# Summing a mixing head's eight slots by halving: the first halving on GpSimd for every head, the last for four heads in one VectorE addition

## The chip, the cores and the metric

The program runs on the 8 cores of one Trainium2 chip. Each core takes two of the 16 sequences and shares nothing with the others. The time is the device time of the slowest core, in microseconds (us). The names of the profile are used for the engines: PE is TensorE's matmul and PEld its weight load, DVE is VectorE, ACT ScalarE, POOL GpSimd, SP SyncE (here it only issues DMAs).

## The reference, cut to what matters

Four layers run one after the other: a gated long convolution (here "mixing"), a mixture of experts, a cross attention and a feed-forward layer. The change lies in the first one alone:

```python
def _L0_xattn_ref(k, v, q, ssm_kernel, D, head_dim):      # k = v = ctx, q = layernorm(x); head_dim 8
    B, HD, L = k.shape                                    # 256 rows are 32 heads of 8; L = 512
    H = HD // head_dim
    k_ = k.reshape(B, H, head_dim, L)
    ...
    kv = jnp.einsum('bhil,bhjl->bijhl', k_, v_)           # all 8 x 8 products of a head's rows
    ...                                                   # y: kv convolved along L with the head's taps
    out = y + kv * D[None, None, None, :, None]
    out = jnp.einsum('bijhl,bhil->bjhl', out, q_)         # weighted by q and summed over i
    ...
x = x + jnp.tanh(g_xattn[0]) * _L0_xattn_ref(ctx_2048, ctx_2048, _layernorm(x, axis=-1), ...)
```

Since k and v are the same, `kv` is symmetric in i and j and only 36 of the 64 products are different. The kernel computes those 36, convolves them, and then weights each with the two entries of q that it meets. What is left is a sum over i, eight terms for each output row j. The change is about how these eight terms ("slots") are added.

## The kernel before, in words

`mix_phase` holds the mixing stage as one block with a list of instructions for each engine, written out by hand. Engines meet only through semaphores: `wait_ge(s, n)` holds an engine's list until `s` has counted n, and `.then_inc(s, 1)` counts when an instruction is done. Position along L is the partition (128 of them, `LB` = 4 blocks), and 32 heads (`MH`) are taken one after the other, in groups of four (`QUAD`).

For a head h:
- SyncE fetches its skewed taps (`mix_skew`, six buffers, 256 KB each; `skew_in`), after the convolution six heads earlier has ended.
- GpSimd makes the products of a whole group (`products(g)`: `mix_kv`, L246 and L248), ScalarE their squares. Products of group g + 2 are made after head 4g + 3.
- TensorE convolves (`convolve(h)`, L390, four matmuls, each in two passes in the profile) into one of four PSUM banks (`mix_psY`; `conv_ok`). It must wait for the gate of head h - 4, which frees the bank (`z_ok`).
- VectorE gates (`gate(h)`): three multiplications of PSUM by `mix_qq` (L486, L488, L491: 256, 192 and 64 elements a partition) into the slots of `mix_z`. That tile is a ring of four heads (`RING`); each has for 4 blocks 8 slots of `SLOTW` = 22 elements, so 704 elements. The gate waits until the ring's place has been read.
- The slots are summed (`sums(h)`), two heads behind the gate (`LAG` = 2). Three of four heads are `halved`: GpSimd first adds slots 0 to 3 to slots 4 to 7 (L286, `mix_zs`, 352 elements; `half_ok`), and VectorE reduces the four that are left with a `tensor_reduce` (L503). The fourth head of a group isn't halved: VectorE reduces its eight slots by itself. Each leaves 88 elements in `mix_o` (`sum_ok`).
- After a group, VectorE folds the wrapped columns of `mix_o` (L507, 96 elements; `fold_ok`), and ScalarE copies it to `mix_oc` (L362; `oc_ok`), which frees this half of `mix_o` for the group after next.

Between heads each list has other work. VectorE: the low parts `gu_lo` after heads 10 to 13 (L537), `r_lo` after 16 (L541), adding the first 16 heads' rows to `x` after 21, their statistics after 22, normalisation (L470, `mix_xn`) after 25. GpSimd: after the heads in `PIECES` one `split` each, a subtraction of 512 elements (L260 to L269: `cr_lo`, `w_lo`), and `roots(2)` after 23 (`mix_rstd`, for which the normalisation waits). TensorE: after head 20 the transposes of `mix_oc` (L402), for which four groups must be copied, and after 27 those of `mix_xn` (L412). When the 32 heads are done TensorE makes the key projections (L437), transposes the second half of `mix_oc` as soon as group 7 is copied, and all engines meet in a barrier before the experts' stage.

The order on VectorE is this loop (an excerpt):

```python
for h in range(MH):
    gate(h)
    if h >= LAG:
        sums(h - LAG)
    if 10 <= h < 10 + LB:
        ...
```

## Time and profile before

| | |
|---|---|
| median of 3 runs | 434.75 us (434.03 to 452.25) |
| the profiled execution | 433.15 us |
| its slowest core (6), first to last instruction | 431.4 us (all cores: 425.2 to 431.4) |
| TensorE matmul busy on core 6 | 360.2 us, 83% |
| VectorE busy | 278.1 us, 64% |
| ScalarE busy | 176.0 us, 41% |
| GpSimd busy | 192.6 us, 45% |

The profiled execution lies 1.75 us above its slowest core's span: what a launch needs around the instructions. All shares are over the whole span, in which four stages with different limits follow each other. The mixing stage is the first 100 us of it. Busy TensorE is not TensorE at its peak, since its matmuls are pipelined and its clock has two levels (granted 1.00 or 0.50 of 2.4 GHz).

### The profile page before, as it was taken

The page shows a single profiled execution, that of the slowest core. Times are in us where ns is not written, and L with a number is a line of the kernel's source. Part 1 is how long each engine was busy: PE and PEld are TensorE (multiplying, and loading weights), DVE is VectorE, ACT ScalarE, POOL GpSimd, SP SyncE. Part 2 cuts the span into 40 slices and gives each one's busy share as a digit, 9 for nine tenths or more (in the row PEclk, how much of TensorE's full clock was granted, in tenths as well). Part 3 has the DMA queues.
Part 4 walks back from the last instruction along what each step waited for, and adds up shares of the span by engine and source line. Part 5 has one row for each costly group of instructions (what it writes and reads, how often), then busy time and mean ns, then how long its engine had stood idle before and what let it go on. Part 6 is the DMA issues. An engine that isn't in the chain of part 4 may idle for free.

```text
span 431.4 us, 5242 instructions; the slowest of 8 cores (425.2 to 431.4 us)
## 1 busy us (share of the span) xinstructions
PE 360.2 (83%) x1692; PEld 249.6 (58%) x1692; DVE 278.1 (64%) x462; ACT 176.0 (41%) x318; POOL 192.6 (45%) x196
## 2 busy tenths in 40 slices
PE   1697777777999999999999819998986989759796
PEld 1586667665888888888887604432332332248585
DVE  4584999987733546271448619885784882886672
ACT  2252311026432342242311415775673777716170
POOL 5467577514802113130311516498382674434821
PEclk9996899688999999999999975598896999978999
DMA  5999896232585362520313564659454431082341
GB/s 145 197 200 243 223 218 112 61 146 74 157 294 183 139 157 89 201 75 0 102 64 120 186 176 147 195 158 272 101 99 100 113 112 40 17 288 60 136 146 50
DMA packets 25541, 60.36 MB, mean 140 GB/s; under 512 B 5340, under 2 KB 5596, under 8 KB 24742
## 3 DMA queue, kind: packets, MB, share of 16 engines
q1 hardware_dynamic: 20122, 44.45, 36.0%
q0 software_dynamic: 3520, 10.75, 10.0%
q10 hardware_dynamic: 1872, 4.82, 3.8%
q8 instruction: 14, 0.23, 0.2%
q14 instruction: 13, 0.11, 0.1%
HBM read 50.49 MB, written 9.08 MB: 138 GB/s over the span
## 4 chain that ended last, share of the span: by engine, by line
PE 59%; DVE 6%; DMA 5%; ACT 2%; SPq 2%; issue 2%; ACTq 0%; DVEq 0%
PE att_psS L1401 7%; PE att_psO L1326 6%; PE moe_psD L768 4%; PE moe_psD L767 4%; PE moe_psD L769 4%; PE att_psB L1367 3%; PE moe_psU L767 3%; PE moe_psG L767 3%; PE moe_psG L768 3%; PE moe_psU L769 3%; PE moe_psG L769 3%; PE moe_psU L768 3%; DMA att_qk<-att_mrow 3%; DVE att_nmax L1440 2%; DMA att_lay<-gu_hi 1%
## 5 line engine op out<-in xcount | busy, mean ns | idle before, releaser
L1440 DVE TENSOR_REDUCE att_nmax<-att_psS 128x1 f32<-128x512 f32 x128 | 79.6, 682 | 26.8 <-PE att_psS L1401 26.3
L1307 ACT ACTIVATE att_pt<-att_psB 128x512 f32<-128x512 f32 x128 | 68.4, 592 | 34.7 <-PE att_psB L1367 24.8
L1401 PE MATMUL att_psS<-att_qk 52*128 52x512 f32 x128 | 55.0, 536 | 12.2 <-DVE att_nmax L1440 10.3
L390 PE MATMUL mix_psY<-mix_kv,mix_skew 128*128 128x288 f32 (+3 forms) x256 | 53.5, 373 | 13.4 <-DMA mix_skew<-taps_pad 10.3
L1367 PE MATMUL att_psB<-att_qk 52*128 52x512 f32 x128 | 56.0, 531 | 7.3 <-DMA att_qk<-att_mrow 5.6
L390 PEld LDWEIGHTS mix_psY<-mix_kv,mix_skew 128*128 128x128 f32 x256 | 47.5, 224 | 19.7 <-issue 12.0
L670 POOL TENSOR_TENSOR moe_hid<-moe_hid,cwb 128x512 f32<-128x512 f32 x12 | 19.0, 1591 | 82.7 <-DVE moe_hid L895 61.8
L1401 PEld LDWEIGHTS att_psS<-att_qk 52*128 52x128 f32 x128 | 25.2, 221 | 47.5 <-DVE att_nmax L1440 27.9
L895 DVE TENSOR_TENSOR moe_hid<-moe_psU,moe_act_g 128x512 f32<-128x512 f32 x15 | 10.4, 691 | 50.7 <-issue 31.6
L1367 PEld LDWEIGHTS att_psB<-att_qk 52*128 52x128 f32 x128 | 23.7, 210 | 20.7 <-ACT att_pt L1307 11.8
L1326 PE MATMUL att_psO<-att_pt,att_va 128*32 128x512 f32 x224 | 32.7, 662 | 0.9 <-ACT att_pt L1307 0.5
L726 ACT ACTIVATE moe_act_g<-moe_psG 128x512 f32<-128x512 f32 x15 | 8.9, 597 | 60.0 <-PE moe_psG L769 60.0
L286 POOL TENSOR_TENSOR mix_zs<-mix_z 128x352 f32<-128x352 f32 x24 | 22.3, 932 | 22.0 <-DVE mix_z L491 22.0
L1527 POOL TENSOR_TENSOR ffn_dn_lo<-ffn_dn_raw,ffn_dn_hi 128x512 fp32r<-128x512 f32 x12 | 19.3, 1641 | 9.1 <-ACT ffn_dn_hi L1547 9.1
L503 DVE TENSOR_REDUCE mix_o<-mix_zs 128x88 f32<-128x352 f32 x24 | 18.0, 754 | 4.1 <-ACT mix_oc L362 4.1
L1664 DVE TENSOR_TENSOR ffn_gu_lo<-ffn_gu_raw,ffn_gu_hi 128x1024 fp32r<-128x1024 f32 x12 | 19.4, 1646 | 0.4 <-ACT ffn_gu_hi L1534 0.3
L768 PE MATMUL moe_psD<-moe_dn_lo,moe_h_hi 128*128 128x512 f32 x48 | 19.2, 399 | 0.0
L767 PE MATMUL moe_psD<-moe_dn_hi,moe_h_hi 128*128 128x512 f32 x48 | 18.9, 394 | 0.0
L486 DVE TENSOR_TENSOR mix_z<-mix_psY,mix_qq 128x256 f32<-128x256 f32 x32 | 13.4, 417 | 8.5 <-PE mix_psY L390 6.7
L769 PE MATMUL moe_psD<-moe_dn_hi,moe_h_lo 128*128 128x512 f32 x48 | 18.8, 392 | 0.0
L362 ACT ACTIVATE mix_oc<-mix_o 128x256 f32<-128x256 f32 x8 | 3.3, 413 | 36.6 <-DVE mix_o L507 36.6
L412 PE MATMUL mix_psQ<-ident,mix_xn 128*128 128x128 f32 x24 | 5.6, 400 | 12.5 <-DVE mix_xn L470 12.5
(284 smaller groups left out, 850.6 us busy)
## 6 DMA issues: line engine op xcount, KB each, us to landing
mix_skew<-taps_pad SPq DMA_DIRECT2D x32, 256.0 KB, 6.1
gu_raw<-in_moe_gu SPq DMA_DIRECT2D x4, 1536.0 KB, 6.9
ffn_gu_raw<-in_ffn_gu POOLq DMA_DIRECT2D x16, 256.0 KB, 4.8
ffn_gu_raw<-in_ffn_gu SPq DMA_DIRECT2D x8, 512.0 KB, 7.7
moe_dn_raw<-in_moe_dn SPq DMA_DIRECT2D x5, 768.0 KB, 5.3
att_qk<-att_lay POOLq DMA_DIRECT2D x16, 208.0 KB, 5.1
att_qk<-att_lay SPq DMA_DIRECT2D x30, 104.0 KB
cwb<-cw_rows SPq DMA_DIRECT2D x12, 256.0 KB
```

The source lines that it names most:

```text
L286: pool.tensor_tensor(zs[:, h % RING], z[:, h % RING, :, 0:4, :], z[:, h % RING, :, 4:8, :], ALU.add).then_inc(half_ok, 1)
L390: mm = pe.matmul(psY[h % 4][:, lag * PAIRS:LB * PAIRS], skew[:, h % SKEWS, lag * P:(lag + 1) * P], kv[:, g % 2, h % QUAD, 0:LB - lag, :].r ...
L767: pe.matmul(o, w_hi, x_hi, start=first, stop=False)
L768: pe.matmul(o, w_hi, x_lo, start=False, stop=False)
L769: return pe.matmul(o, w_lo, x_hi, start=False, stop=last)
L1307: act.activation(pt[:, e % PTS, k, j, :], psB[(8 * e + i) % 3][:], ACT.Exp).then_inc(exp_ok, 1)
L1326: mm = pe.matmul(psOut(g)[2 * HD * h:2 * HD * (h + 1), :], va[:, b, k, h0 + h, :], pt[:, (2 * g + h // 2) % PTS, k, h % 2, :], start=(k == ...
L1367: pe.matmul(psB[n % 3][:], rows_of(j)[:, e % SLOTS, 1, k * P:(k + 1) * P], rows_of(j)[:, e % SLOTS, 0, :], start=True, stop=True).then_inc ...
L1401: pe.matmul(psS[n % 3][:], rows_of(j)[:, u % SLOTS, 0, k * P:(k + 1) * P], rows_of(j)[:, u % SLOTS, 1, :], start=True, stop=True).then_inc ...
L1440: dve.tensor_reduce(nmax[:, u % 2, j, k:k + 1], psS[n % 3][:], AX.X, ALU.max, negate=True).then_inc(max_ok, 1)
L1527: pool.tensor_tensor(part("dn_lo", e)[:, k, :], raw("dn", e)[:, k, :], part("dn_hi", e)[:, k, :], ALU.subtract).then_inc(dnlo_ok, 1)
L1664: dve.tensor_tensor(part("gu_lo", e)[:, k, :], raw("gu", e)[:, k, :], part("gu_hi", e)[:, k, :], ALU.subtract).then_inc(gulo_ok, 1)
```

## The change

The eight slots are added in three halvings. GpSimd makes the first one for all 32 heads instead of for 24 (L281 in the changed kernel, L286 before). VectorE makes the second for each head with a `tensor_tensor` of 176 elements into a new tile `mix_zq` (2 groups x 4 heads x 4 blocks x 2 slots x 22), and the third for the four heads of a group in one `tensor_tensor` of 352 elements (`join_ok`), before the same fold. The ring's places are now always freed by `half_ok`. The wait for ScalarE's copy (`oc_ok`) moves from a group's first sum to the third halving; the first sum waits for the third halving of two groups before.

```diff
-    halved = lambda h: h % 4 != 3
-    halves = [0]
-    for h in range(MH):
-        halves.append(halves[-1] + halved(h))
...
-        o = sb("o", [P, 2, QUAD, LB, SLOTW]); oc = sb("oc", [P, LB, MH, PAIRW])
+        zq = sb("zq", [P, 2, QUAD, LB, 2, SLOTW]); o = sb("o", [P, 2, QUAD, LB, SLOTW]); oc = sb("oc", [P, LB, MH, PAIRW])
...
             for h in range(MH):
-                if halved(h):
-                    pool.wait_ge(z_ok, 3 * (h + 1))
-                    if h >= RING:
-                        pool.wait_ge(sum_ok, h - RING + 1)
-                    pool.tensor_tensor(zs[:, h % RING], z[:, h % RING, :, 0:4, :], z[:, h % RING, :, 4:8, :], ALU.add).then_inc(half_ok, 1)
+                pool.wait_ge(z_ok, 3 * (h + 1))
+                if h >= RING:
+                    pool.wait_ge(sum_ok, h - RING + 1)
+                pool.tensor_tensor(zs[:, h % RING], z[:, h % RING, :, 0:4, :], z[:, h % RING, :, 4:8, :], ALU.add).then_inc(half_ok, 1)
...
-                if h >= RING and halved(h - RING):
-                    dve.wait_ge(half_ok, halves[h - RING + 1])
-                elif h >= RING:
-                    dve.wait_ge(sum_ok, h - RING + 1)
+                if h >= RING:
+                    dve.wait_ge(half_ok, h - RING + 1)
...
             def sums(h):
                 g, i = divmod(h, QUAD)
-                if halved(h):
-                    dve.wait_ge(half_ok, halves[h + 1])
-                else:
-                    dve.wait_ge(z_ok, 3 * (h + 1))
+                dve.wait_ge(half_ok, h + 1)
                 if i == 0 and g >= 2:
-                    dve.wait_ge(oc_ok, g - 1)
-                dve.tensor_reduce(o[:, g % 2, i], (zs if halved(h) else z)[:, h % RING].rearrange("p l s w -> p l w s"), AX.X, ALU.add).then_inc(sum_ok, 1)
+                    dve.wait_ge(join_ok, g - 1)
+                dve.tensor_tensor(zq[:, g % 2, i], zs[:, h % RING, :, 0:2, :], zs[:, h % RING, :, 2:4, :], ALU.add).then_inc(sum_ok, 1)
                 if i == QUAD - 1:
                     dve.wait_ge(sum_ok, h + 1)
+                    if g >= 2:
+                        dve.wait_ge(oc_ok, g - 1)
+                    zz = zq[:, g % 2].rearrange("p h l s w -> p (h l) s w")
+                    dve.tensor_tensor(o[:, g % 2].rearrange("p h l w -> p (h l) w"), zz[:, :, 0], zz[:, :, 1], ALU.add).then_inc(join_ok, 1)
+                    dve.wait_ge(join_ok, g + 1)
                     oo = o[:, g % 2].rearrange("p h l w -> p (h l) w")
                     dve.tensor_tensor(oo[:, :, 0:WRAP * BC], oo[:, :, 0:WRAP * BC], oo[:, :, PAIRW:], ALU.add).then_inc(fold_ok, 1)
```

The lists of TensorE, ScalarE and SyncE keep their order. On VectorE, the end of a group (here gate 17, then the sum of head 15) before:

```order
L486 TENSOR_TENSOR mix_z<-mix_psY,mix_qq 128x4x4x16 [waits half_ok,conv_ok]
L488 TENSOR_TENSOR mix_z<-mix_psY,mix_qq 128x4x3x16
L491 TENSOR_TENSOR mix_z<-mix_psY,mix_qq 128x4x16
L503 TENSOR_REDUCE mix_o<-mix_z 128x88 [waits z_ok]
L507 TENSOR_TENSOR mix_o<-mix_o 128x16x6 [waits sum_ok]
```

and the same place in the changed kernel:

```order
L479 TENSOR_TENSOR mix_z<-mix_psY,mix_qq 128x4x4x16 [waits half_ok,conv_ok]
L481 TENSOR_TENSOR mix_z<-mix_psY,mix_qq 128x4x3x16
L484 TENSOR_TENSOR mix_z<-mix_psY,mix_qq 128x4x16
L493 TENSOR_TENSOR mix_zq<-mix_zs 128x176 [waits half_ok]
L499 TENSOR_TENSOR mix_o<-mix_zq 128x352 [waits oc_ok,sum_ok]
L502 TENSOR_TENSOR mix_o<-mix_o 128x16x6 [waits join_ok]
```

The group's last sum now waits for GpSimd instead of for VectorE's own gate, and one more instruction stands ahead of the fold.

On GpSimd, from the halving of head 22 to those of 24 and beyond, before (`mix_kv` are the products of heads 28 to 31, `mix_rstd` is `roots(2)`):

```order
L286 TENSOR_TENSOR mix_zs<-mix_z 128x352 [waits sum_ok,z_ok]
L246 TENSOR_TENSOR mix_kv<-mix_cT 128x16x48 [waits conv_ok]
L248 TENSOR_TENSOR mix_kv<-mix_cT 128x16x8
L254 TENSOR_TENSOR mix_rstd<-mix_vare,mhalf 128x2 [waits mix_vare_ok]
L286 TENSOR_TENSOR mix_zs<-mix_z 128x352 [waits sum_ok,z_ok]
L269 TENSOR_TENSOR w_lo<-gu_raw,w_hi 128x512 [waits whi_ok]
```

and in the changed kernel (x2 are heads 22 and 23):

```order
L281 TENSOR_TENSOR mix_zs<-mix_z 128x352 [waits sum_ok,z_ok] x2
L242 TENSOR_TENSOR mix_kv<-mix_cT 128x16x48 [waits conv_ok]
L244 TENSOR_TENSOR mix_kv<-mix_cT 128x16x8
L250 TENSOR_TENSOR mix_rstd<-mix_vare,mhalf 128x2 [waits mix_vare_ok]
L281 TENSOR_TENSOR mix_zs<-mix_z 128x352 [waits sum_ok,z_ok]
L265 TENSOR_TENSOR w_lo<-gu_raw,w_hi 128x512 [waits whi_ok]
```

The halving of head 23, which waits for gate 23, now stands ahead of the products and of `mix_rstd`; the same holds for the last head of each group.

## Rows read from the trace of the kernel before

**Rows 1.** Three stretches: length, busy per engine (count), PEclk, DMA share, GB/s.

```profile
core 6: us, PE busy (x) PEld busy (x) DVE busy (x) ACT busy (x) POOL busy (x), PEclk, DMA share, GB/s
...
36.00:56.00 20.00, 16.05 (x66) 13.98 (x67) 13.50 (x27) 6.88 (x11) 10.06 (x10) 0.76 0.92 218
56.00:75.00 19.00, 14.72 (x80) 13.21 (x78) 18.43 (x45) 2.82 (x5) 15.31 (x16) 0.91 0.79 175
75.00:94.00 19.00, 12.72 (x62) 10.97 (x63) 17.56 (x43) 2.58 (x6) 8.77 (x10) 0.81 0.36 118
```

**Rows 2.** TensorE in time order: start, length, instruction, [idle before, what ended it].

```profile
23.40 8.03 PE L390 MATMUL mix_psY<-mix_kv,mix_skew 128*128 128x288 f32 x48
...
36.35 7.06 PE L390 MATMUL mix_psY<-mix_kv,mix_skew 128*128 128x288 f32 x24 [3.20 <-DMA mix_skew<-taps_pad]
...
50.75 4.14 PE L390 MATMUL mix_psY<-mix_kv,mix_skew 128*128 128x288 f32 x24 [0.51 <-DMA mix_skew<-taps_pad]
...
62.52 1.89 PE L402 MATMUL mix_psO<-ident,mix_oc 128*128 128x128 f32 x8 [2.50 <-ACT mix_oc L362]
...
80.55 1.97 PE L412 MATMUL mix_psQ<-ident,mix_xn 128*128 128x128 f32 x8 [3.02 <-DVE mix_xn L470]
```

**Rows 3.** VectorE in time order, gates 17 to 19 and the sums between.

```profile
59.63 0.41 DVE L486 TENSOR_TENSOR mix_z<-mix_psY,mix_qq 128x256 f32<-128x256 f32 x1
...
60.36 1.36 DVE L503 TENSOR_REDUCE mix_o<-mix_z 128x88 f32<-128x704 f32 x1
61.75 0.26 DVE L507 TENSOR_TENSOR mix_o<-mix_o 128x96 f32<-128x96 f32 x1
61.93 0.42 DVE L486 TENSOR_TENSOR mix_z<-mix_psY,mix_qq 128x256 f32<-128x256 f32 x1
...
62.53 0.22 DVE L491 TENSOR_TENSOR mix_z<-mix_psY,mix_qq 128x64 f32<-128x64 f32 x1
62.66 0.76 DVE L503 TENSOR_REDUCE mix_o<-mix_zs 128x88 f32<-128x352 f32 x1
63.34 0.41 DVE L486 TENSOR_TENSOR mix_z<-mix_psY,mix_qq 128x256 f32<-128x256 f32 x1
```

**Rows 4.** Whole span, by tile or line: durations min/median/max ns; waits in us.

```profile
L286 POOL TENSOR_TENSOR mix_zs<-mix_z x24: 920/931/948, 19.3 to 88.9; 128x352 f32<-128x352 f32 x24
L503 DVE TENSOR_REDUCE mix_o<-mix_zs x24: 734/744/827, 23.9 to 90.9; 128x88 f32<-128x352 f32 x24
...
  ACT mix_oc L362: 4.1, 1
...
L507 DVE TENSOR_TENSOR mix_o<-mix_o x8: 257/259/993, 29.8 to 92.9; 128x96 f32<-128x96 f32 x8
...
L246 POOL TENSOR_TENSOR mix_kv<-mix_cT 128x768 f32<-128x768 f32 x7 | 10.7, 1534 | 0.9 <-PE mix_psY L390 0.9
```

**Rows 5.** VectorE in time order: additions and subtractions of two SBUF tensors.

```profile
36.29 0.56 DVE L507 TENSOR_TENSOR mix_o<-mix_o 128x96 f32<-128x96 f32 x1
...
47.02 0.94 DVE L537 TENSOR_TENSOR gu_lo<-gu_raw,gu_hi 128x768 fp32r<-128x768 f32 x1
...
49.26 1.54 DVE L537 TENSOR_TENSOR gu_lo<-gu_raw,gu_hi 128x768 fp32r<-128x768 f32 x1
...
52.90 0.99 DVE L507 TENSOR_TENSOR mix_o<-mix_o 128x96 f32<-128x96 f32 x1
```

**Rows 6.** GpSimd in time order, at the same places.

```profile
34.92 1.81 POOL L286 TENSOR_TENSOR mix_zs<-mix_z 128x352 f32<-128x352 f32 x2
...
47.37 1.73 POOL L266 TENSOR_TENSOR cr_lo<-cwb,cr_hi 128x512 fp32r<-128x512 f32 x1 [3.49 <-ACT cr_hi L365]
49.06 0.93 POOL L286 TENSOR_TENSOR mix_zs<-mix_z 128x352 f32<-128x352 f32 x1
...
52.51 1.26 POOL L266 TENSOR_TENSOR cr_lo<-cwb,cr_hi 128x512 fp32r<-128x512 f32 x1
```

**Rows 7.** VectorE in time order: the last gate's last part and the last fold.

```profile
90.03 0.24 DVE L491 TENSOR_TENSOR mix_z<-mix_psY,mix_qq 128x64 f32<-128x64 f32 x1
...
92.94 0.26 DVE L507 TENSOR_TENSOR mix_o<-mix_o 128x96 f32<-128x96 f32 x1
```

More of the change, by code:

```diff
@@ L180, in mix_phase @@
         xn_ok = sem("mix_xn_ok"); qt_ok = sem("qt_ok"); qq_ok = sem("qq_ok"); kv_ok = sem("kv_ok"); sq_ok = sem("sq_ok"); gu0_in = [sem(f"gu0_in{k}") for k in range(LB)]; conv_ok = sem("conv_ok")
-        z_ok = sem("z_ok"); half_ok = sem("half_ok"); sum_ok = sem("sum_ok"); fold_ok = sem("fold_ok"); oc_ok = sem("oc_ok"); ot_ok = sem("ot_ok")
+        z_ok = sem("z_ok"); half_ok = sem("half_ok"); sum_ok = sem("sum_ok"); join_ok = sem("join_ok"); fold_ok = sem("fold_ok"); oc_ok = sem("oc_ok"); ot_ok = sem("ot_ok")
         x1_ok = sem("x1_ok"); zt_ok = sem("zt_ok"); cr_in = [sem(f"cr_in{b}") for b in range(BC)]; chi_ok = sem("chi_ok"); w_in = sem("w_in"); whi_ok = sem("whi_ok")
```

## The prediction

> **What bounds the kernel now.** I read the busy time by stretch first, then one engine's instructions in time order, then the groups that the change touches. The mixing stage takes the first 100 us. TensorE convolves head after head; VectorE (DVE) gates each result out of PSUM into `z` and sums the eight slots; GpSimd (POOL) adds the two halves of the slots and also prepares the next heads' products and the low parts of split tensors. The changed edits all lie here. In 36 to 56 us nobody is full and TensorE idles for the skewed taps' DMA (3.20 us before 36.35, 0.51 before 50.75) [rows 1, 2]. Head 17's convolution ends at 54.89, but its gate starts at 59.63 [rows 2, 3]: VectorE is 4.7 us late, and from there to 94 us it is the pacer: busy 18.43 of 19.00 and 17.56 of 19.00 us [rows 1]. TensorE's own pauses there end with VectorE's work: 2.50 us before 62.52 for `mix_oc`, 3.02 us before 80.55 for `mix_xn` [rows 2]. After the stage TensorE runs on with little idle, so what the stage loses or gains should reach the end almost whole. I assume one for one.
>
> **What is removed from VectorE.** A reduction of 352 elements costs 0.68 us from its start to the next instruction's (62.66 to 63.34); the 704-element one of every fourth head, whose result the wrap-around fold waits for, 1.39 (60.36 to 61.75); the fold 0.18 [rows 3]. One group of four heads: 3 x 0.68 + 1.39 + 0.18 = 3.61 us.
>
> **What is added.** An addition's price comes from the gate. Its first two parts (256 and 192 elements) take 0.60 us to issue, its third (64) 0.13 [rows 3], so an element costs (0.60 - 2 x 0.13) / (448 - 128) = 1.06 ns and an instruction 0.06. `mix_zq` (176 elements) then costs 0.25 us, and 0.37 where its result is waited for at once (0.15 of latency, as 0.42 for 256 elements has, 0.18 of elements, 0.04 for the semaphore); the join (352) 0.56, the fold 0.18. A group: 3 x 0.25 + 0.37 + 0.56 + 0.18 = 1.86. On paper VectorE saves **1.75 us a group, 14 us in all**. GpSimd gains eight additions of 0.93 [rows 4], 7.4 us.
>
> By the Trainium skill, "VectorE: DVE Perf Modes", section on the perf-mode tiers, a reduction runs at one element per cycle of 0.96 GHz, like a float32 addition. Then 352 elements would cost about 0.43 and a group would save 0.5 us instead of 1.75, which would put my sum some 5 us higher for the four groups that decide. The rows show 1.9 ns per element, and they decide.
>
> **What the saving meets.** The reductions read one SBUF tensor; the new additions read two, and GpSimd reads SBUF at the same time. The trace has such pairs. The fold normally takes 0.26 (eight of them: 257 minimum, 993 maximum) [rows 4]. At 36.29 it took 0.56 and ended 0.12 after GpSimd's pair of halvings (34.92 + 1.81 = 36.73); at 52.90 it took 0.99 and ended 0.12 after `cr_lo` (52.51 + 1.26 = 53.77). The 768-element `gu_lo` at 49.26 took 1.54 and ended 0.81 after the halving of 49.06; 768 x 1.06 ns is 0.81. The other way round, `cr_lo` at 47.37 took 1.73 instead of 1.26, behind `gu_lo` (47.02 to 47.96) [rows 5, 6]. So a two-input addition on VectorE waits for the whole GpSimd instruction that runs, and then does all its elements. The 24 reductions never did: 734 to 827 ns whatever GpSimd ran [rows 4]. **The change swaps an instruction that ignores GpSimd for five a group that take turns with it.**
>
> The Trainium skill, "SBUF — State Buffer", section "Who interferes with whom", has this as a lock on a shared port, held for a full instruction, and names the reduction as never taking part. It speaks against this change; by that rule, with which rows 4 to 6 agree, the 14 us are not to be had.
>
> **Price of one turn.** GpSimd's instructions in a group are now four halvings of 0.93, a product of 1.53 and about 1.5 splits of 1.26 [rows 4, 6]. A VectorE instruction that arrives at random in one of them waits the sum of squares over twice the sum: 8.2 / 14.3 = 0.57 us. Times GpSimd's share of the time: 15.31 / 19 = 0.81 in 56 to 75 us, so 0.46 each; with the added halvings 0.61 in 75 to 94 and 0.60 in 36 to 56, so 0.35 each [rows 1]. The lower end is nothing: the addition is queued right behind the gate's third part, and GpSimd's halving of that head starts only when the gate has ended, so a GpSimd that has caught up is beaten to it. The upper end is a full 0.93.
>
> **The sum, by stretch.**
> - Heads 8 to 17. Two groups: -3.5 of work, +10 x 0.35 = +3.5 of turns. But sum 8 no longer waits for ScalarE's copy (4.1 us of VectorE idle in one piece [rows 4]); it waits for the join of group 0, long done. Gate 11 cannot come before its convolution, at about 42, so of these 4.1 us VectorE can fill two sums, a gate (0.73) and one `gu_lo` (0.87): 2.1. Term -2.1, between 0 and the -4.7 of a VectorE that is no longer late at head 17.
> - 56 to 75 us. GpSimd was busy 15.3; two more halvings 1.9, ten `mix_zq` 1.8 and two to three joins 0.9 of elements make 19.9 us of work that excludes each other, in 19.0: at least +0.9. By random waits: VectorE 18.4 - 2.5 x 1.75 + 12.5 x 0.46 = 19.8, and its 0.6 idle: 20.4, +1.4. Term +1.5 (0.9 to 2).
> - The chain at a group's end. The last `mix_zq`, the join and the fold each wait for the one before, so whatever GpSimd has queued gets in between: a whole 0.93 instead of 0.35 to 0.46, twice a group. Three groups times 2 x 0.5, if GpSimd always has work: 3.0. It has some half of the time: +1.7 (0 to 3.0).
> - Before the turn. GpSimd's order puts the halving of head 23 ahead of the products and of `mix_rstd`, for which the normalisation waits, and for that TensorE: +0.9, or nothing where VectorE is late by itself. I take +0.9, since TensorE idles there already [rows 2].
> - 75 to 94 us otherwise: -2.25 x 1.75 + 11 x 0.35 = 0.
> - The tail. From the last gate's end (90.03 + 0.24) to the last fold's (92.94 + 0.26) it is 2.93 us [rows 7]. After: a halving 0.93 + 0.04, then 0.37 + 0.56 + 0.26 = 2.16. Term -0.8. The two late sums ahead of it fit beside the halving.
> - ScalarE's table, TensorE's and SyncE's lists don't change; the weights' DMA that waits for `gu_lo` may start a few us sooner, among skews that land with time to spare. Nothing. The new wait on `join_ok` (sum 0 of a group, two groups on) is met long before; that on `oc_ok` has moved to the join, behind which the next gate is queued, and ScalarE copies within 0.5 us of the fold. Nothing.
>
> -2.1 + 1.5 + 1.7 + 0.9 - 0.8 = **+1.2 us**. The profiled execution took 433.15, so 434.35; it lies 1.6 below the median of 434.75, on which I forecast **436.0**.
>
> **The rivals.**
> 1. *The turns cost next to nothing*, VectorE always slipping in ahead. Then VectorE needs 2.92 + 1.86 = 4.8 us a group, 1.2 a head, less than TensorE's 8.03 / 6 = 1.34 [rows 2], and TensorE paces: 54.89 + 14 x 1.34 + transposes 1.9 and 2.0 + some 3 of waiting for `mix_xn` = 80.5, and the last gate 0.8 later against 90.27: -9.0, with a little given back by the clock at the half level after pauses: -8.5, **426.2**. For it: the order behind the gate. Against: four of the fold's and the `gu_lo`'s rows. Chance 0.08, half of it beyond 2%. Between it and the forecast (half the turns, 429 to 432): 0.07.
> 2. *Slower: GpSimd becomes the bound.* If it falls two heads behind, the gate itself waits for `half_ok` (the ring has four places), and every one of the five turns is a full 0.93, not 0.46. Place: heads 16 to 27, two such groups in the stretch of 0.81 and two behind it: 4 x 5 x 0.48 x half = +4.8, so +6.0: **440.8**. It decides once GpSimd's work, 15.3 + 1.9, and its own waits pass the stretch's 19.0; it is 1.8 short. Chance 0.17, of it 0.07 beyond 2%.
> 3. *The change does nothing seen*: another core or the clock of the attention stage sets the end, as cores differ by 6 us. 435 +- 1, 0.05, inside the forecast's range.
>
> The forecast with its own range of 431.5 to 439 has 0.63. A range of **431 to 441** leaves out rival 1, some of what lies between, and the far part of rival 2: about 0.2. The edge of 2% is 8.7 us, about what a measurement of this kernel can tell from no change: faster 0.05, same 0.87, slower 0.08.
>
> **What would show it.** In the profile of the changed kernel: `mix_zq` 0.33 us where GpSimd is idle, but a mean of 0.6 to 0.9; the join's mean near 1; GpSimd's halvings no longer all 0.93; VectorE's gate 17 at 57 to 58 us; the last fold at 92 to 95; the expert stage starting within 3 us of where it does now. If `mix_zq` shows 0.33 nearly always, rival 1 holds; if gates show idle time that a halving ended, rival 2. I am wrong if two-input additions on strided slots meet GpSimd otherwise than the contiguous ones of rows 5.

## The result, and the profile after

| | |
|---|---|
| the changed kernel, first measurement | median 454.5 us (452.06 to 455.36, 4 executions) |
| the kernel before, all executions shown beside it | 434.03, 434.75, 452.25, 449.49 us |
| ratio | 1.047 [1.0403, 1.0537]: slower |
| the same two kernels measured again, on a second chip (15) | 437.03 against 435.88 us, ratio 1.006 [1.0022, 1.0098] |
| and again, on a third (7) | 437.03 against 434.86 us, ratio 1.007 [1.0028, 1.0112] |

The forecast was 436.0 us, 431 to 441. The first measurement lies 13.5 us above that range. All four executions of the changed kernel in that first measurement had two to four cores at a lower granted clock (0.83 to 0.86 over the span, where the others have 0.90 to 0.93). The medians are over all executions, while the ratios and their intervals leave out those in which one die lags behind the other; in the first measurement that kept 455.36 and 454.24, held back on both dies alike, beside 434.03 and 434.75. So the 1.047 compares disturbed executions with executions that are 20 us shorter. The kernel before has times of this size too, 452.25 and 449.49; their clocks are not on record.

The spans of the profiled execution, core by core (clock: the mean granted one over the span):

```profile
core 0: 421.7 us, clock 0.926
core 1: 431.6 us, clock 0.912
core 2: 450.5 us, clock 0.843
core 3: 450.6 us, clock 0.845
core 4: 451.5 us, clock 0.843
core 5: 453.0 us, clock 0.843
core 6: 423.8 us, clock 0.923
core 7: 428.7 us, clock 0.920
```

Four cores stand at 450.5 to 453.0 us and four at 421.7 to 431.6, with the same instructions. Where they part is read from one stretch in the expert stage, first core 6, then core 5 (columns as in [rows 1]: length, busy and count of PE, PEld, DVE, ACT and POOL, PEclk, DMA share, GB/s):

```profile
110.00:250.00 140.00, 133.62 (x605) 108.83 (x604) 67.92 (x86) 43.76 (x66) 32.51 (x24) 1.00 0.46 144
```

```profile
110.00:250.00 140.00, 140.00 (x539) 115.91 (x538) 59.91 (x70) 38.02 (x55) 26.39 (x18) 0.81 0.36 116
```

Core 5 has TensorE busy for all of the 140 us and gets through 539 matmuls where core 6 does 605, at a granted clock of 0.81 instead of 1.00 (2.4 GHz). The 0.81 is not an average of the two levels named ahead (1.00 and 0.50): it stands in each of the seven pieces of 20 us that make up this stretch. From its first matmul of experts to its first of attention such a core takes 154 to 155 us; the other four, and all cores of the kernel before, take about 136. That is 19 us, and the change touches nothing there.

The mixing stage is best read from the repeated measurement on the third chip, whose cores were all even (426.8 to 433.3 us, clocks 0.908 to 0.923). Core 6 is the slowest there as it was before, so its rows answer to the rows of before one by one. The three stretches of [rows 1]:

```profile
36.00:56.00 20.00, 14.65 (x65) 12.56 (x66) 19.86 (x35) 6.45 (x11) 15.26 (x14) 0.84 0.90 261
56.00:75.00 19.00, 14.68 (x80) 13.00 (x78) 18.73 (x46) 2.82 (x5) 16.34 (x16) 0.93 0.54 153
75.00:94.00 19.00, 13.33 (x60) 11.11 (x60) 16.00 (x45) 1.96 (x5) 14.51 (x14) 0.82 0.29 106
```

In the first stretch VectorE is busy 19.86 us where it was busy 13.50, for 35 instructions instead of 27: most of the rise is waiting that counts as busy. In the second, where VectorE was full before (18.43 of 19.00), TensorE gets through as much as it did (14.68 against 14.72).

TensorE's pauses, to set against [rows 2] (start, length, instruction, [idle before, what ended it]):

```profile
55.40 5.78 PE L385 MATMUL mix_psY<-mix_kv,mix_skew 128*128 128x288 f32 x24 [3.28 <-DVE mix_z L484]
...
63.30 1.23 PE L397 MATMUL mix_psO<-ident,mix_oc 128*128 128x128 f32 x8 [2.12 <-ACT mix_oc L357]
...
80.47 1.12 PE L407 MATMUL mix_psQ<-ident,mix_xn 128*128 128x128 f32 x4 [3.69 <-DVE mix_xn L465]
```

The first pause is new: before 55.40 TensorE waits 3.28 us for a gate. The two others stand where they stood, at 2.12 instead of 2.50 us and 3.69 instead of 3.02.

The new instructions over the whole span, to set against [rows 4] (durations min/median/max in ns):

```profile
L281 POOL TENSOR_TENSOR mix_zs<-mix_z x32: 913/960/1210, 20.1 to 91.5; 128x352 f32<-128x352 f32 x32
L493 DVE TENSOR_TENSOR mix_zq<-mix_zs x32: 322/338/3141, 24.0 to 92.6; 128x176 f32<-128x176 f32 x32
L499 DVE TENSOR_TENSOR mix_o<-mix_zq x8: 525/1133/1473, 30.0 to 93.0; 128x352 f32<-128x352 f32 x8
L502 DVE TENSOR_TENSOR mix_o<-mix_o x8: 257/258/872, 31.2 to 93.6; 128x96 f32<-128x96 f32 x8
```

A `mix_zq` takes 0.33 us if nothing is in its way, as forecast, but its mean is 0.66 and one took 3.14. The join's median is 1.13 against 0.53 undisturbed. In time order on VectorE, the group's end that [rows 3] shows:

```profile
58.85 0.41 DVE L479 TENSOR_TENSOR mix_z<-mix_psY,mix_qq 128x256 f32<-128x256 f32 x1
...
59.58 1.16 DVE L493 TENSOR_TENSOR mix_zq<-mix_zs 128x176 f32<-128x176 f32 x1
60.77 1.13 DVE L499 TENSOR_TENSOR mix_o<-mix_zq 128x352 f32<-128x352 f32 x1
61.93 0.87 DVE L502 TENSOR_TENSOR mix_o<-mix_o 128x96 f32<-128x96 f32 x1
62.72 0.41 DVE L479 TENSOR_TENSOR mix_z<-mix_psY,mix_qq 128x256 f32<-128x256 f32 x1
```

and GpSimd at the same time:

```profile
59.27 1.27 POOL L262 TENSOR_TENSOR cr_lo<-cwb,cr_hi 128x512 fp32r<-128x512 f32 x1
60.49 2.19 POOL L281 TENSOR_TENSOR mix_zs<-mix_z 128x352 f32<-128x352 f32 x2
```

This is the picture of the forecast, three turns in a row. `mix_zq` ends at 60.74, which is the end of `cr_lo` (60.54) and its own 176 elements. GpSimd's pair of halvings takes 2.19 us instead of twice 0.93, since it has to wait for VectorE's additions in its turn. From gate 17 to gate 18 it takes 62.72 - 58.85 = 3.87 us, where the reduction needed 61.93 - 59.63 = 2.30 [rows 3].

### The profile page after: what moved, and what is told of

Read it like the earlier page. It is cut to its first block, busy times and chain, and to the rows that moved or that the text cites. A ratio compares the mean times of both kernels' runs of the same rounds, so it can differ in the third digit from the quotient of the medians.

```text
span 453.0 us, 5271 instructions; the slowest of 8 cores (421.7 to 453.0 us)
## 1 busy us (share of the span) xinstructions
PE 383.9 (85%) x1692; PEld 267.1 (59%) x1692; DVE 282.6 (62%) x470; ACT 176.5 (39%) x318; POOL 204.3 (45%) x204
## 4 chain that ended last, share of the span: by engine, by line
PE 58%; DMA 6%; DVE 5%; SPq 3%; ACT 2%; issue 2%; POOL 0%; ACTq 0%; DVEq 0%; POOLq 0%
PE att_psS L1396 6%; PE att_psO L1321 5%; PE moe_psD L762 4%; PE moe_psD L764 4%; PE moe_psD L763 4%; PE moe_psU L762 4%; PE moe_psG L762 3%; PE moe_psU L763 3%; PE moe_psG L763 3%; PE moe_psG L764 3%; PE moe_psU L764 3%; PE att_psB L1362 3%; DMA att_rec<-att_rec_rows 2%; DMA att_qk<-att_mrow 2%; DVE att_nmax L1435 1%
## 5 line engine op out<-in xcount | busy, mean ns | idle before, releaser
L1302 ACT ACTIVATE att_pt<-att_psB 128x512 f32<-128x512 f32 x128 | 68.6, 592 | 37.5 <-PE att_psB L1362 28.4
L385 PE MATMUL mix_psY<-mix_kv,mix_skew 128*128 128x288 f32 (+3 forms) x256 | 51.4, 361 | 16.2 <-DMA mix_skew<-taps_pad 9.7
L1396 PE MATMUL att_psS<-att_qk 52*128 52x512 f32 x128 | 57.3, 562 | 8.1 <-DVE att_nmax L1435 6.5
L1362 PE MATMUL att_psB<-att_qk 52*128 52x512 f32 x128 | 57.5, 548 | 7.8 <-DMA att_qk<-att_mrow 6.0
L385 PEld LDWEIGHTS mix_psY<-mix_kv,mix_skew 128*128 128x128 f32 x256 | 45.5, 214 | 22.3 <-issue 15.9
L890 DVE TENSOR_TENSOR moe_hid<-moe_psU,moe_act_g 128x512 f32<-128x512 f32 x15 | 10.4, 691 | 68.8 <-issue 41.5
L281 POOL TENSOR_TENSOR mix_zs<-mix_z 128x352 f32<-128x352 f32 x32 | 31.4, 988 | 17.6 <-DVE mix_z L484 17.6
L1362 PEld LDWEIGHTS att_psB<-att_qk 52*128 52x128 f32 x128 | 24.8, 220 | 22.2 <-ACT att_pt L1302 12.2
L493 DVE TENSOR_TENSOR mix_zq<-mix_zs 128x176 f32<-128x176 f32 x32 | 21.0, 663 | 0.1
L764 PE MATMUL moe_psD<-moe_dn_hi,moe_h_lo 128*128 128x512 f32 x48 | 20.8, 433 | 0.0
L763 PE MATMUL moe_psD<-moe_dn_lo,moe_h_hi 128*128 128x512 f32 x48 | 20.8, 433 | 0.0
L762 PE MATMUL moe_psD<-moe_dn_hi,moe_h_hi 128*128 128x512 f32 x48 | 20.8, 433 | 0.0
L1659 DVE TENSOR_TENSOR ffn_gu_lo<-ffn_gu_raw,ffn_gu_hi 128x1024 fp32r<-128x1024 f32 x12 | 17.5, 1488 | 0.4 <-ACT ffn_gu_hi L1529 0.3
```

The lines of the kernel that those rows point to most:

```text
L281: pool.tensor_tensor(zs[:, h % RING], z[:, h % RING, :, 0:4, :], z[:, h % RING, :, 4:8, :], ALU.add).then_inc(half_ok, 1)
L385: mm = pe.matmul(psY[h % 4][:, lag * PAIRS:LB * PAIRS], skew[:, h % SKEWS, lag * P:(lag + 1) * P], kv[:, g % 2, h % QUAD, 0:LB - lag, :].r ...
L493: dve.tensor_tensor(zq[:, g % 2, i], zs[:, h % RING, :, 0:2, :], zs[:, h % RING, :, 2:4, :], ALU.add).then_inc(sum_ok, 1)
L762: pe.matmul(o, w_hi, x_hi, start=first, stop=False)
L763: pe.matmul(o, w_hi, x_lo, start=False, stop=False)
L764: return pe.matmul(o, w_lo, x_hi, start=False, stop=last)
```

## The experiments

All ten runs were timed against the kernel before on the same chip. Two questions stood after the result. **Does the low clock belong to the change?** If the new mixing stage brings it on, it comes back on other chips; if it belongs to the chip and its moment, the ratio falls to nearly 1. **What do the turns with GpSimd cost?** Theory: all of the 14 us that VectorE saves on paper, because an addition of two SBUF tensors waits for GpSimd's instruction and a reduction doesn't. Rivals: the eight halvings that GpSimd gained, or the longer chain at a group's end, eat the saving. The chain has no run of its own. Free of waits its links take 0.33 + 0.53 + 0.26 = 1.12 us, against 1.36 + 0.26 = 1.62 before [rows 3], so it can only cost through its waits, which the section after this one counts.

In what follows, "mixing" is the mean over the eight cores of the time from the first convolution to TensorE's last matmul of the stage: 83.4 and 82.8 us in two profiles of the kernel before.

**Nothing edited: the kernel before.**

> The kernel before, unchanged, as a control of the measurement. In the run of the changed kernel four of eight cores ran the expert stage at a granted clock of 0.81 instead of 1.00 and took 155 us for it instead of 136; the other four ended at 422 to 432 us, as all cores of the kernel before did. Theory 1 (the lower clock comes from the chip, whatever the kernel): this kernel shows it too in some of its executions, which then take 448 to 455 us, and 432 to 437 us in the others; ratio to the kernel before 1.00. Theory 2 (the change brings it on): never or rarely here, nearly always in the changed kernel.

Measured: 436.56 against 435.88 us, ratio 0.9998 [0.9944, 1.0053].

**Nothing edited: the changed kernel**, on two chips.

> The changed kernel, unchanged. Theory 1: its executions are of two kinds, as those of the kernel before, with cores that end at 422 to 434 us where none is held at 0.81, and the ratio over undisturbed executions is 1.00 +- 0.01; the mixing stage ends 0 to 2 us later than before. Theory 2: at least 4 of 5 executions at 450 us or more, on this chip too, while the kernel before has at most one.

> The changed kernel once more, on whatever chip it gets. In its first measurement four of eight cores were granted 0.81 in the expert stage in nearly all executions, on a second chip in one of 13. If that belongs to the chip and not to the kernel, this run and the kernel before beside it show it about equally often, whatever the chip; the ratio is again 1.00 to 1.01 and the mixing stage ends 0.5 to 1.5 us later than in the kernel before.

Measured: 437.03 both times, ratios 1.006 [1.0022, 1.0098] and 1.007 [1.0028, 1.0112]. Mixing 84.0 and 84.3 us, as in the first profile (84.3). Of these 25 executions one (461.67) had a core with a mean clock of 0.86 or less; of the 93 executions of the kernel before in this section there were six. So here the low clock comes no more often with the change than without it, and the 4.7% don't belong to the change. Why it took all four executions of the changed kernel in the first measurement was not found out; the chip of that measurement is not on record.

**GpSimd halves every head, VectorE still reduces.** The half of the change that GpSimd got, alone, on the kernel before:

```diff
-    halved = lambda h: h % 4 != 3
+    halved = lambda h: True
```

> One part of the change alone: GpSimd makes the first halving for every head, and VectorE keeps its reduction of the four slots left, which reads one tensor. If the turns with GpSimd ate the gain (my theory), this does better than the changed kernel: VectorE saves 0.6 us in each group and pays no turn, reductions stay at 0.73 to 0.83 us, and the mixing stage ends 2 to 3 us sooner than in the kernel before and 3 to 4 us sooner than in the changed one. Rival (GpSimd's eight more halvings, 7.4 us, are what made the changed kernel's mixing late, by its order or by its load): the mixing stage ends as late as in the changed kernel or later.

Measured: 431.86 us, ratio 0.9927 [0.9888, 0.9967], mixing 78.8 us. GpSimd does the same 32 halvings as in the changed kernel, and the stage is 5.4 us shorter than there and 4.4 shorter than before; 3 to 4 and 2 to 3 were expected. On paper VectorE has some 8 us more to do here than in the changed kernel (3 x 0.68 + 0.68 + 0.18 = 2.9 us a group against 1.86), and yet the stage is the shorter one. The rival that those halvings eat the saving falls. VectorE's reductions keep their time whatever GpSimd does (core 3):

```profile
L503 DVE TENSOR_REDUCE mix_o<-mix_zs x32: 727/746/792, 23.7 to 89.1; 128x88 f32<-128x352 f32 x32
```

**The same, with the four slots side by side in SBUF**, so that GpSimd writes with a stride and the reduction reads consecutive elements:

```diff
-        z = sb("z", [P, RING, LB, 8, SLOTW]); zs = sb("zs", [P, RING, LB, 4, SLOTW])
+        z = sb("z", [P, RING, LB, 8, SLOTW]); zs = sb("zs", [P, RING, LB, SLOTW, 4])
...
-                    pool.tensor_tensor(zs[:, h % RING], z[:, h % RING, :, 0:4, :], z[:, h % RING, :, 4:8, :], ALU.add).then_inc(half_ok, 1)
+                    pool.tensor_tensor(zs[:, h % RING].rearrange("p l w s -> p l s w"), z[:, h % RING, :, 0:4, :], z[:, h % RING, :, 4:8, :], ALU.add).then_inc(half_ok, 1)
...
-                dve.tensor_reduce(o[:, g % 2, i], (zs if halved(h) else z)[:, h % RING].rearrange("p l s w -> p l w s"), AX.X, ALU.add).then_inc(sum_ok, 1)
+                dve.tensor_reduce(o[:, g % 2, i], zs[:, h % RING], AX.X, ALU.add).then_inc(sum_ok, 1)
```

> As all_halved, but GpSimd writes the four slots of an element side by side, so that the reduction reads 352 consecutive elements instead of steps of 22. If the 1.9 ns an element of the reduction come from the stride, it falls to about 0.37 + 0.15 = 0.52 us, and the mixing stage gains another 1 to 2 us over all_halved; GpSimd's halving may grow from 0.93. If they belong to the reduction itself, it stays at 0.75 and nothing moves.

Measured: 429.03 us, ratio 0.9875 [0.9836, 0.9913], mixing 77.3 us. No version measured was faster; the one with the fold as a reduction, below, can't be told from it. On core 3:

```profile
L286 POOL TENSOR_TENSOR mix_zs<-mix_z x32: 926/938/1658, 20.1 to 85.9; 128x352 f32<-128x352 f32 x32
L503 DVE TENSOR_REDUCE mix_o<-mix_zs x32: 500/504/520, 23.6 to 86.9; 128x88 f32<-128x352 f32 x32
L507 DVE TENSOR_TENSOR mix_o<-mix_o x8: 257/580/2133, 28.5 to 87.5; 128x96 f32<-128x96 f32 x8
```

The reduction fell from 746 to 504 ns, 0.69 ns for each of its 352 elements, and GpSimd's halving pays nothing for the stride with which it now writes (938 ns both ways). The fold is what now meets GpSimd: median 580 ns, once 2133.

**The third halving for each head** instead of for four together, on the changed kernel:

```diff
+                dve.wait_ge(sum_ok, h + 1)
+                if i == 0 and g >= 2:
+                    dve.wait_ge(oc_ok, g - 1)
+                dve.tensor_tensor(o[:, g % 2, i], zq[:, g % 2, i, :, 0], zq[:, g % 2, i, :, 1], ALU.add).then_inc(join_ok, 1)
                 if i == QUAD - 1:
...
-                    dve.tensor_tensor(o[:, g % 2].rearrange("p h l w -> p (h l) w"), zz[:, :, 0], zz[:, :, 1], ALU.add).then_inc(join_ok, 1)
```

> The changed kernel with the third halving made for each head by itself (88 elements, right behind the second) instead of for four at once: the suspected cost doubled. VectorE's own work grows by 0.4 us a group, and four chained two-input additions stand where one stood. If turns with GpSimd are the cost, each of the new ones waits for a whole GpSimd instruction in about half of the cases, some 1.4 us a group more: the mixing stage ends 5 to 10 us later than in the changed kernel, ratio to the kernel before 1.015 to 1.03. If only the work counts, 1 to 2 us later than in the changed kernel, ratio 1.01.

Measured: 447.81 us, ratio 1.0191 [1.0146, 1.0237], mixing 92.2 us. The added work is nothing in elements, only 24 instructions more, and the stage is 8 us longer than in the changed kernel. On core 0:

```profile
L493 DVE TENSOR_TENSOR mix_zq<-mix_zs x32: 323/332/3487, 20.9 to 97.4; 128x176 f32<-128x176 f32 x32
L497 DVE TENSOR_TENSOR mix_o<-mix_zq x32: 249/860/1199, 21.3 to 97.8; 128x88 f32<-128x88 f32 x32
```

The smaller of the two instructions has the larger median: 860 ns for 88 elements that take 249 alone. In time order, VectorE and then GpSimd:

```profile
56.23 0.21 DVE L484 TENSOR_TENSOR mix_z<-mix_psY,mix_qq 128x64 f32<-128x64 f32 x1
56.36 0.32 DVE L493 TENSOR_TENSOR mix_zq<-mix_zs 128x176 f32<-128x176 f32 x1
56.72 0.86 DVE L497 TENSOR_TENSOR mix_o<-mix_zq 128x88 f32<-128x88 f32 x1
```

```profile
56.52 0.96 POOL L281 TENSOR_TENSOR mix_zs<-mix_z 128x352 f32<-128x352 f32 x1 [0.91 <-DVE mix_z L484]
```

The gate's end releases both the next `mix_zq` and GpSimd's halving. VectorE is first by 0.16 us, and the halving is under way when the second addition comes. So the first two-input addition behind a gate is often free (184 of the 256 `mix_zq` of this execution), and the second nearly never: 24 of its 256 third halvings were. The join for four heads, which the change has, is the cheaper choice of the two by 8 us.

**GpSimd's splits replaced by fills**, in the changed kernel and in the one before. `cr_lo` and `w_lo` are filled with zero, which leaves the low parts of two split tensors out of the computation:

```diff
-                    pool.tensor_tensor(cr_lo[:, b, k], cr[:, b, k], cr_hi[:, b, k], ALU.subtract).then_inc(s["clo_ok"], 1)
+                    pool.memset(cr_lo[:, b, k].bitcast(F32), 0.0).then_inc(s["clo_ok"], 1)
...
-                    pool.tensor_tensor(w_lo[:, n - 6], w_raw[:, n - 6], w_hi[:, n - 6], ALU.subtract).then_inc(s["wlo_ok"], 1)
+                    pool.memset(w_lo[:, n - 6].bitcast(F32), 0.0).then_inc(s["wlo_ok"], 1)
```

> The changed kernel, in which GpSimd fills cr_lo and w_lo with zeros (seven instructions that only write) instead of computing them, so the low parts of the context rows and of the attention weights are left out of the result. The fills take about 0.5 us instead of 1.26. By my theory additions of VectorE that fall on a fill don't wait for it, mix_zq falls from a mean of 0.65 to about 0.5 us, and the mixing stage ends 2 to 4 us sooner than in the changed kernel, by more than the same edit brings in the kernel before. If turns don't matter, the two kernels gain the same.

> The same edit in the kernel before (low parts of the context rows and of the attention weights left out). Its reductions never wait for GpSimd; only the fold and gu_lo do. The mixing stage ends 0 to 1.5 us sooner than in the kernel before: ratio 0.997 to 1.00.

Measured: 432.9 us, ratio 0.9929 [0.9885, 0.9974], and 431.77 us, ratio 0.9895 [0.9859, 0.9931]; mixing 80.3 (3.9 us less than the changed kernel's mean of 84.2) and 79.6 us (3.6 less than 83.1). I had looked for a gain in the changed kernel above all, and both gained alike, which is what I had written down for turns that don't matter; the gain of the kernel before lies outside its 0 to 1.5 us, and `mix_zq` fell from a mean of 0.66 to 0.60, not to 0.5. What became shorter is still VectorE's waiting, in both. In the kernel before, the fold fell from a mean of 0.44 to 0.30 us, `gu_lo` from 1.21 to 1.05 and `r_lo` from 0.86 to 0.19, 2.5 us in all; in the changed kernel the `mix_zq` lost 1.7 us, the four `gu_lo` 1.1 and the folds 0.6, 3.4 in all. So the expectation was wrong in taking the kernel before for one that hardly waits; how much each turn costs the stage can't be read from this pair, and some 1 us of the gain of the kernel before stays open. Whether a fill takes a turn can be read at one place only, VectorE first, core 1:

```profile
57.28 0.32 DVE L493 TENSOR_TENSOR mix_zq<-mix_zs 128x176 f32<-128x176 f32 x1
```

```profile
56.94 0.52 POOL L262 MEMSET cr_lo<- 128x512 f32 x1
```

The fill runs until 57.46, so `mix_zq` starts 0.18 us before its end and takes its undisturbed 0.32, as on the other seven cores (0.32 to 0.33). Behind the last 0.16 us of a halving the `mix_zq` of head 29 takes 0.36 on all cores of the third chip. This speaks for a fill of GpSimd that takes no turn, by a difference of 0.04 us; no `mix_zq` starts earlier in a fill, so more than that is not shown.

**The fold as a reduction too**, on the version with the slots side by side. ScalarE then copies in two parts, since the folded columns come to a tile of their own:

```diff
-                    dve.tensor_tensor(oo[:, :, 0:WRAP * BC], oo[:, :, 0:WRAP * BC], oo[:, :, PAIRW:], ALU.add).then_inc(fold_ok, 1)
+                    both = bass.AP(tensor=oo.tensor, offset=oo.offset, ap=[list(oo.ap[0]), [SLOTW, QUAD * LB], [1, WRAP * BC], [PAIRW, 2]])
+                    dve.tensor_reduce(ow[:, g % 2].rearrange("p h l w -> p (h l) w"), both, AX.X, ALU.add).then_inc(fold_ok, 1)
```

> slots_last with the fold made by a reduction of two elements each (192 in, 96 out, into a small tile of its own), and ScalarE's copy in two parts. The fold of slots_last takes 0.73 us on average where it would need 0.26: it still takes turns with GpSimd. A reduction should take 0.45 to 0.55 and never wait. Expected: 0 to 2 us off the mixing stage against slots_last, ratio to the kernel before 0.983 to 0.988. If ScalarE's longer copy holds up the next stage instead, the same or up to 1 us worse than slots_last.

Measured: 430.23 us, ratio 0.9878 [0.983, 0.9925], mixing 77.2 us: the same as without it (429.03, 77.3). The fold no longer waits (core 1), but ScalarE's two copies, 340 and 268 ns where one took 417, can give back 0.2 us at a group's end. The folds take a mean of 0.36 us here against 0.73 in the version before, 3 us a core; from the first convolution to the end of gate 31 VectorE is then idle for 15.0 us instead of 12.2, so the time saved became idle time.

```profile
L510 DVE TENSOR_REDUCE mix_ow<-mix_o x8: 354/356/360, 27.9 to 87.5; 128x96 f32<-128x192 f32 x8
```

**The fourth head's first halving on VectorE**, the rest as changed (GpSimd's list leaves these eight halvings out; the cut is from VectorE's `sums`):

```diff
+                if halved(h):
+                    dve.wait_ge(half_ok, halves[h + 1])
+                else:
+                    dve.wait_ge(z_ok, 3 * (h + 1))
+                    ...
+                    dve.tensor_tensor(zs[:, h % RING], z[:, h % RING, :, 0:4, :], z[:, h % RING, :, 4:8, :], ALU.add).then_inc(own_ok, 1)
+                    dve.wait_ge(own_ok, g + 1)
```

> The changed kernel, but every fourth head's first halving is made by VectorE (352 elements, two inputs) and GpSimd keeps its 24. GpSimd is spared 7.4 us and its products come as early as in the kernel before; VectorE gets 0.56 us a group more and one more turn. If the turns are the cost of the change, this is no better than the changed kernel: ratio 1.005 to 1.02. If GpSimd's added halvings (load or order) are the cost, the mixing stage ends 1 us or more sooner than in the changed kernel: ratio 0.995 to 1.00.

Measured: 437.23 us, ratio 1.0069 [1.0022, 1.0116], mixing 84.9 us: nothing gained or lost against the changed kernel. Taking the eight halvings away from GpSimd doesn't help. This run alone doesn't show why, as VectorE gets eight additions of 0.53 us and their turns in exchange; that VectorE's kind of instruction is what costs rests on the version with every head halved on GpSimd.

## Why the prediction was wrong, by its own steps

**The step that missed** is "what the stage loses or gains should reach the end almost whole. I assume one for one." The stage grew by 1.1 us (the mean of three profiles of the changed kernel, 84.2, less the mean of two of before, 83.1; the forecast's sum was 1.2). The end came 20 us later in the first measurement (454.5 against 434.75), from an expert stage at a granted clock of 0.81 on two to four cores. I took "TensorE runs on with little idle" as a promise that the stage behind takes what it took. It is none: a stage whose TensorE is full is the one whose time the granted clock sets (539 matmuls in 140 us at 0.81, 605 at 1.00). The warning stood in the times and not in the trace: one of the three of before, 452.25, lay 4% above the others, and my range took in no such execution. What the runs show in place of one for one is a stage behind that takes 136 us at a granted 1.00 and 154 to 155 at 0.81, whatever mixing did. The two repetitions (437.03 and 437.03, both inside 431 to 441) show that the change itself is not what brought it.

**The rest is about +0.65%, 2.6 to 3 us, not +1.2.** The intervals, 0.2% to 1.1%, hold 1.2 us at their lower end. The mean undisturbed core is 1.8 to 2.1 us longer than before (430.3 and 430.4 against 428.3 to 428.5). Mixing gives 1.1 of this; where the rest arises isn't settled.

**VectorE's paper saving: right in its size.** 0.33 us for a free `mix_zq`, 0.53 for a free join, 0.26 for the fold. That the waits use it up was right too: above those, per core, 10.4 us in the `mix_zq`, 3.8 in the joins and 0.4 more in the folds; with the 1.8 more of `gu_lo`, 16.4 us. Two more, `r_lo` (0.7) and the normalisation (1.6), make it 18.7 against 14 saved. The stage lost less than these 4.7 us because VectorE had idle time (4.1 us in one piece [rows 4]): from the first convolution to the end of gate 31 it is busy 64.2 us before and 68.6 after, and idle 9.0 and 6.5, in the means of the cores of two and three profiles. The stretch so grew by 1.8 us, and the tail gave 0.5 back.

**The price of a turn: right on average, wrong in each stretch.** The forecast had 0.35 in heads 8 to 17 and 0.46 in 56 to 75 us. On the third chip, in the mean of the cores, the nine `mix_zq` from gate 8 to gate 17 took 8.07 us, 0.57 each above the free 0.33; from gate 17 to gate 31 (57 to 89 us) the fourteen took 7.59, 0.21 above. An estimate from random arrivals doesn't hold, for the arrivals are not random. On this chip the same eleven heads wait on all eight cores, 2, 3, 6, 7, 10, 11, 15, 18, 19, 23 and 30, and the other 21 on none; the two other profiles of the changed kernel have the same eleven, but for one on one core. Nearly all `mix_zq`, those that wait and those that don't, start right behind a gate's third part. What differs is GpSimd: a free one finds it idle or with at most 0.17 us of an instruction left, one that waits finds it 0.25 us or more before the end of a product, a split or a halving. Where those stand in GpSimd's list decides: four of the nine `mix_zq` between gate 8 and gate 17 wait, among them the longest (3.14 us, head 6), and four of the fourteen behind.

**Heads 8 to 17: forecast -2.1, measured +0.5** (first convolution to gate 17, 42.1 to 42.5, means of the cores; on core 6 alone -1.5; the second profile of the kernel before has 41.5). Not only did a turn cost more. The other two-input instructions there, which I had left at their old price, now meet a fuller GpSimd: the four `gu_lo` went from 4.85 to 6.61 us and `r_lo` from 0.86 to 1.52, in VectorE and GpSimd:

```profile
52.51 2.02 DVE L532 TENSOR_TENSOR gu_lo<-gu_raw,gu_hi 128x768 fp32r<-128x768 f32 x1
54.45 0.41 DVE L479 TENSOR_TENSOR mix_z<-mix_psY,mix_qq 128x256 f32<-128x256 f32 x1
```

```profile
50.28 2.19 POOL L281 TENSOR_TENSOR mix_zs<-mix_z 128x352 f32<-128x352 f32 x2
52.43 1.28 POOL L262 TENSOR_TENSOR cr_lo<-cwb,cr_hi 128x512 fp32r<-128x512 f32 x1
```

`gu_lo` waits for `cr_lo` (to 53.71) and adds its 0.8, and the gate behind it is the one that TensorE's new pause before 55.40 waits for.

**Gate 17 to gate 31: forecast +1.5, +1.7 and +0.9, together +4.1, measured +1.2** (30.6 to 31.8). The `mix_zq` were cheap here, as above. The chain's term was there, but smaller: a join waited 0.39 us on average, where my terms make some 0.7 of it (0.35 to 0.46 for the turn and 1.7 / 6), and a fold 0.30, which waited 0.10 before. The +0.9 before the turn is a term of another kind: `mix_rstd` now ends at 79.24 behind halving and products, and then the normalisation itself meets GpSimd, which I hadn't priced:

```profile
79.28 2.54 DVE L465 TENSOR_SCALAR mix_xn<-x,mix_mv,mix_rstd 128x512 f32<-128x512 f32 x2 [0.30 <-POOL mix_rstd L250]
```

```profile
79.21 0.92 POOL L281 TENSOR_TENSOR mix_zs<-mix_z 128x352 f32<-128x352 f32 x1
80.09 1.45 POOL L265 TENSOR_TENSOR w_lo<-gu_raw,w_hi 128x512 fp32r<-128x512 f32 x1
```

Before, the same two took 0.99 from the first's start to the second's end:

```profile
79.96 0.99 DVE L470 TENSOR_SCALAR mix_xn<-x,mix_mv,mix_rstd 128x512 f32<-128x512 f32 x2
```

Together the two took 2.63 us on the mean of the cores, 1.07 before. A normalisation has one SBUF tensor and two scalars a partition as inputs, and takes turns all the same.

**The tail: forecast -0.8, measured -0.5** (3.76 to 3.23 us from gate 31 to the copy, means). On core 6 the last fold is at 93.56, inside the 92 to 95:

```profile
91.34 1.62 DVE L493 TENSOR_TENSOR mix_zq<-mix_zs 128x176 f32<-128x176 f32 x3
93.00 0.53 DVE L499 TENSOR_TENSOR mix_o<-mix_zq 128x352 f32<-128x352 f32 x1
93.56 0.26 DVE L502 TENSOR_TENSOR mix_o<-mix_o 128x96 f32<-128x96 f32 x1
```

Against [rows 7] the piece from the last gate's end (91.42) to the last fold's is 93.82 - 91.42 = 2.40 instead of 2.93.

So the sum of +1.2 came out near the stage's +1.1 by luck, from errors that cancel: 2.6 too little in heads 8 to 17, 2.9 too much behind them.

**The signs I had named**: `mix_zq` at 0.33 with a mean of 0.66 (0.6 to 0.9 expected), the join's mean 1.0, halvings up to 1.21, the expert stage starting 0.8 us later than before in the first profile (102.3 against 101.5). Gate 17 came at 57.6 on the mean of the cores and at 58.85 on core 6 (57 to 58 expected), since heads 8 to 17 gave nothing.

**The reduction's price and the length of a wait.** On the reduction I let the row decide against the Trainium skill, "VectorE: DVE Perf Modes", section on the perf-mode tiers. The experiment with the slots side by side puts both in their place: 500 to 504 ns, and 746 with a stride. A free join, an addition of the same 352 elements, takes 525. So the trace agrees with the Trainium skill, that a reduction runs at the rate of a float32 addition, where the elements lie side by side. The 1.9 ns per element was a matter of the access pattern, not of reductions.

With the lock that the Trainium skill has in "SBUF — State Buffer", section "Who interferes with whom", held for a full instruction, the row of 59.58 to 60.74 agrees. The longest `mix_zq` shows that the wait can be longer than one instruction; VectorE and then GpSimd:

```profile
34.03 3.14 DVE L493 TENSOR_TENSOR mix_zq<-mix_zs 128x176 f32<-128x176 f32 x1
```

```profile
33.14 1.35 POOL L256 TENSOR_TENSOR zhi<-cwb,zhi 2x512 fp32r<-2x512 f32 x1
34.46 0.91 POOL L281 TENSOR_TENSOR mix_zs<-mix_z 128x352 f32<-128x352 f32 x1
35.34 1.52 POOL L242 TENSOR_TENSOR mix_kv<-mix_cT 128x768 f32<-128x768 f32 x1
```

## What to carry to other kernels

Before VectorE's work is cut into smaller instructions, ask of each form whether it takes turns with GpSimd: here a reduction that was slower on paper and never waited beat two additions that were half its length, and each further two-input addition right behind a gate cost up to a whole GpSimd instruction. Whether the first one waits can be read from the two engines' lists, since it is the same heads on every core: look at what the other engine has queued ahead of the release, not at its mean load. Cheaper than fewer operations was another layout: slots side by side made the same reduction a third shorter (1.25% of the kernel together with GpSimd halving every head, which alone gave 0.7%). And where one of the shown times lies 4% above the rest, a second measurement on another chip comes before any explanation of a slowdown of that size.

## What the runs showed of the hardware

- A VectorE addition that waits for GpSimd doesn't always get in at the next boundary. Of the 256 `mix_zq` of a profiled execution 168 didn't wait, 72 waited for one GpSimd instruction, 8 for two and 8 for three in a row; the last are one on each core, at the same place, as the 3.14 us at 34.03. Why these boundaries are passed over stays open.
- The reduction's cost depends on how it reads: 504 ns for 352 elements with the four summed ones side by side, 746 with them 22 apart. But 192 elements summed in pairs 16 apart took only 356, (504 - 356) / 160 = 0.93 ns an element, so it is not every stride that costs; which does is open. GpSimd's strided writing cost nothing (938 ns both ways).
- Which `mix_zq` waits is fixed by the order of the lists: the same eleven heads of 32 on all eight cores.
- A `tensor_scalar` of VectorE with a single SBUF tensor takes turns with GpSimd (two took 2.63 us instead of 1.07). A fill on GpSimd seems to take none: with 0.18 us of it left a `mix_zq` took 0.32, where one behind 0.16 of a halving took 0.36.
- Some cores were granted a steady 0.81 instead of 1.00 for a whole expert stage, and took 155 us instead of 136 for it, while other cores of the same die kept 1.00.
